# Score masks of a graph attention kernel: two loads and a predicated copy on VectorE in place of two selects and an addition on GpSimd

## Chip, cores and metric
One Trainium2 chip, 8 of its cores. Each core works on 16 of the 128 graphs, on its own; the weights are the same for all. The time is that of the slowest core, in device microseconds (us).

## What is computed
x has 128 graphs of S = 128 nodes with H = 384 features each, adj is the 0/1 adjacency of each graph. Two layers run one after the other, then a residual and a normalisation:

```python
adj_tri = jnp.triu(adj, k=1)
diag_mask = jnp.triu(adj, k=0) - adj_tri
for l in range(2):
    u_left = einsum('bih,bjh->bij', h, einsum('bsh,oh->bso', h, W_left[l])) / temper
    u_right = einsum('bih,bjh->bij', h, einsum('bsh,oh->bso', h, W_right[l])) / temper
    u = u_left * adj_tri + u_left * diag_mask + u_right * swapaxes(adj_tri, 1, 2)
    delta_exp_u = jnp.exp(u) * adj
    attention = delta_exp_u / (sum(delta_exp_u, axis=2, keepdims=True) + 1e-10)
    h_lin = einsum('bsh,oh->bso', h, W_lin[l]) + b_lin[l]
    h = relu(layer_norm(attention @ h_lin, ln_a[l], ln_b[l]))
out = layernorm(x + h)
```

The mask of the scores is thus adj[i, j] on and above the diagonal and adj[j, i] below it, the mask behind the exponential is adj itself.

## The kernel before
A core's 16 graphs are four quads of four graphs. A unit is one layer of one quad; there are 8, in the order of (layer, quad) (0,0), (0,1), (0,2), (1,0), (0,3), (1,1), (1,2), (1,3), called units 0 to 7. So units 0, 1, 2 and 4 are those of the first layer, and each quad's mask is first used there. Products are taken in three passes over a high and a low part of each operand (names ending in _hi and _lo).

On TensorE a unit is: six groups (sides, L454) into a ring of four banks ps_r; two linear products (linear, L487); the scores of four graphs (scores, L501) into ps_u; two more linear products. The context products of a unit (context, L517), attention times linear, come only within the next unit: for a unit of layer 0 behind that unit's groups k = 1, 2, 3 and 5 (context_after, L125). The first of them waits for p_lo of its unit.

Beside it, ScalarE takes the high parts (sides_high L629, linear_high L638, attention_high L657), the exponential (L651), and the high part of the next unit's input, h_hi (L595 to L604); for a unit of layer 1 this input is first made by relu_affine (L606) out of blocks that SyncE has moved. VectorE takes the low part of the groups (sides_low L808), the linear sums (linear_sum L816), the statistics and normalisation of the unit before, the transposes of its result in four pieces (turn_blocks L918), and the scores: select_scores (L833) copies the right scores over the left ones where use_right, a fixed triangle of ones below the diagonal (in the transposed layout), says so; mask_scores (L842) multiplies by masks[.][:, 0, :]; behind the exponential attention (L849) multiplies by masks[.][:, 1, :], and attention_low (L856) leaves p_lo. GpSimd takes the low parts of the input (h_low, L1162) and of the linear products (linear_low, L1167), powers for the deviations (sd), and the masks.

What sets the order is code written out by hand for each engine. On VectorE, in a unit of the loop at L1004: six sides_low with the statistics of the unit before among them, linear_sum 0, the normalisation, linear_sum 1, three transposes (L1041), in unit 0 three weight subtractions (weights_low, L1044), the selection (L1049), the masked product (L1052), the last transpose (L1056), the rest of the attention, and two linear sums. In unit 4, which follows a unit of layer 1, there stand an addition of the residual and four output statistics in front of the selection and four aggregations behind it (L1046 to L1051).

Masks: load_masks (L360) on SyncE loads two tiles for a quad, 128x512 fp32 and 256 KB each: the transposed adjacency into masks[q % 3][:, 1, :], the other into adj_nat, of which there is one only. So the load of the next quad waits until the mask is made (mask_done, L362). On GpSimd make_masks (L1205) selects one triangle of each and adds them into masks[.][:, 0, :]. It runs before the loop for quad 0, at the start of units 1 and 2 for quads 1 and 2, and in unit 4 behind two linear_low for quad 3.

SyncE runs one queue in order. Around the masks it holds: load_masks(0); later weights; load_masks(1), a row table (576 KB), a column table (3 KB) and load_x of unit 2's input (768 KB, L358); load_masks(2); the 16 moves of unit 0's transposed blocks (move_blocks, L380), which wait for the four transposes made in unit 1 and feed relu_affine in unit 2; the input of unit 4.

Of the kernel before, what the change touches and what calls it, by code (L numbers as in the profile page):

```python
# [26 lines left out]
QB = 4  # L27


def gnn_attention_resnorm_kernel(nc, x_nat, x0_t, x_t, adj_pair, w0_blocks, w1_side, w_lin_t, rows, cols, out):  # L30
    fp32, fp32r, bf16, i32 = mybir.dt.float32, mybir.dt.float32r, mybir.dt.bfloat16, mybir.dt.int32
    ALU, ACT = mybir.AluOpType, mybir.ActivationFunctionType

    B, S, H = x_nat.shape
# [9 lines left out]
    NM = 3  # L44
# [20 lines left out]
    def quad(u):  # L65
        return UNITS[u][1]

    def is_unit(u, l=None):
        return 0 <= u < NU and (l is None or layer(u) == l)
# [71 lines left out]
    with ctx:  # L141
# [3 lines left out]
        def sem(name):  # L145
            return ctx.enter_context(nc.semaphore(name))
# [12 lines left out]
        use_right = sb("use_right", [P, QB, S], i32)  # L159
# [26 lines left out]
        masks = [sb(f"masks{n}", [P, 2, QS]) for n in range(NM)]  # L186
# [88 lines left out]
        bias_hi_done, bias_lo_done = sem("bias_hi_done"), sem("bias_lo_done")  # L275
        const_done, right_done = sem("const_done"), sem("right_done")
        w_hi_done, w_lo_done = sem("w_hi_done"), sem("w_lo_done")
        mask_step, mask_done = sem("mask_step"), sem("mask_done")
        h_hi_done, h0_lo_done, h_lo_done = sem("h_hi_done"), sem("h0_lo_done"), sem("h_lo_done")
        g_done, g_hi_done, g_lo_done = sem("g_done"), sem("g_hi_done"), sem("g_lo_done")  # L280
        lin_done, lin_sum_done = sem("lin_done"), sem("lin_sum_done")
# [60 lines left out]
        def _(sp):  # L342
# [17 lines left out]
            def load_masks(q):  # L360
                if q >= 1:
                    sp.wait_ge(mask_done, q)  # L362
                if q >= NM:
                    sp.wait_ge(p_full_done, UNIT_OF[1, q - NM] + 1)
                sp.dma_start(masks[q % NM][:, 1, :], adj_pair[q, :, 1, :]).then_inc(adj_loaded, 16)
                sp.dma_start(adj_nat[:, :], adj_pair[q, :, 0, :]).then_inc(adj_loaded, 16)

            def load_residual(u):
# [420 lines left out]
        def _(dve):  # L789
# [13 lines left out]
            def weights_low(l, kind):  # L803
                dve.wait_ge(w_hi_done, w_steps(l, kind))
                nc.vector.tensor_tensor(w_lo(l, kind), raw_w[kind], w_hi(l, kind).bitcast(fp32),
                                        ALU.subtract).then_inc(w_lo_done, 1)
# [19 lines left out]
            def linear_low_last(b):  # L826
# [3 lines left out]
                nc.vector.tensor_tensor(lin_lo[u % 2][:, b, 0:H], lin_sum(u, b), lin_hi[u % 2][:, b, 0:H].bitcast(fp32),  # L830
                                        ALU.subtract).then_inc(lin_lo_last_done, 1)

            def select_scores(u, i):  # L833

                bs = soft_parts(u)[i]
                sl = slice(score_slot(u, bs.start), score_slot(u, bs.start) + len(bs))
                dve.wait_ge(right_done, 1)
                dve.wait_ge(u_done, QB * u + bs.stop)
                nc.vector.copy_predicated(ps_u[:, sl, 0:S], use_right[:, bs.start:bs.stop, :],
                                          ps_u[:, sl, S:2 * S]).then_inc(u_sel_done, 1)  # L840
# [163 lines left out]
            for u in range(LAST):  # L1004
# [37 lines left out]
                if u == 0:  # L1042
                    for kind in range(3):
                        weights_low(1, kind)  # L1044
                if is_unit(v, 1):
                    add_residual(v, [3])  # L1046
                    for b in range(QB):
                        output_stats(v, b)
# [112 lines left out]
        def _(pool):  # L1161
# [40 lines left out]
                pool.wait_ge(relu_out_done, POOL_RES.index(b) + 1)  # L1202
                nc.gpsimd.tensor_tensor(y[n][:, b, 0:H], y[n][:, b, 0:H], residual(LAST)[:, b, :], ALU.add).then_inc(pool_res_done, 1)

            def make_masks(q):  # L1205

                mask = masks[q % NM]
                pool.wait_ge(adj_loaded, 32 * (q + 1))
                nc.gpsimd.affine_select(out=adj_nat[:, :], in_=adj_nat[:, :], compare_op=ALU.is_gt, fill=0.0,
                                        base=0, pattern=[[0, QB], [1, S]], channel_multiplier=-1).then_inc(mask_step, 1)  # L1210
                nc.gpsimd.affine_select(out=mask[:, 0, :], in_=mask[:, 1, :], compare_op=ALU.is_ge, fill=0.0,
                                        base=0, pattern=[[0, QB], [-1, S]], channel_multiplier=1).then_inc(mask_step, 1)
                pool.wait_ge(mask_step, 2 * (q + 1))
                nc.gpsimd.tensor_tensor(mask[:, 0, :], mask[:, 0, :], adj_nat[:, :], ALU.add).then_inc(mask_done, 1)

            nc.gpsimd.memset(use_right[:, :, :], 1).then_inc(const_done, 1)
            nc.gpsimd.memset(exponents[:, 0, :], 0.5).then_inc(const_done, 1)
            nc.gpsimd.memset(exponents[:, 1, :], -0.5).then_inc(const_done, 1)
            pool.wait_ge(const_done, 3)
            nc.gpsimd.affine_select(out=use_right[:, :, :], in_=use_right[:, :, :], compare_op=ALU.is_gt, fill=0.0,  # L1220
                                    base=0, pattern=[[0, QB], [1, S]], channel_multiplier=-1).then_inc(right_done, 1)
            make_masks(0)

            for u in range(LAST):
                if u >= 1 and is_unit(u, 0) and quad(u) < NM:
                    make_masks(quad(u))
                if is_unit(u - 1, 1):
                    deviation(u - 1, 0)
                    scale_a(u - 1, 0)
                    deviation(u - 1, 1)  # L1230
                    shift_b(u - 1, 0)
                    scale_a(u - 1, 1)
                    shift_b(u - 1, 1)
                h_low(u + 1, 0)
                h_low(u + 1, 1)
                if is_unit(u - 1, 0):
                    deviation(u - 1, 0)
                h_low(u + 1, 2)
                linear_low(u, 0)
                linear_low(u, 1)  # L1240
                if is_unit(u, 0) and quad(u) >= NM:
                    make_masks(quad(u))
                if is_unit(u - 1, 1):
                    output_rstd(u - 1, 0)
                for b in range(2, QB):
                    linear_low(u, b)
# [70 lines left out]
```

## Time and profile before

| what | us |
|---|---|
| median of 3 runs | 226.25 (224.65 to 226.85) |
| profiled execution, whole | 224.4 |
| its span, slowest core | 222.7 (cores 222.0 to 222.7) |
| TensorE matmuls, busy | 208.4 (94%), 1176 of them |
| VectorE busy | 161.1 (72%) |
| ScalarE busy | 112.6 (51%) |
| GpSimd busy | 110.7 (50%) |
| GpSimd's additions of masks (L1214), four | 1.29 each |
| read from memory, written | 12.72 MB, 3.15 MB |

The times of all rows are of the profiled execution, counted from the start of its span. PE is TensorE, DVE VectorE, ACT ScalarE, POOL GpSimd, SPq the queue of SyncE. A row of the timeline gives start, duration, engine, line, operation, output and inputs, shape, and in brackets the time for which the engine had been idle and what ended that. Rows that merge several instructions (x2, x16) give the time from the first start to the last end. Matmuls overlap: their starts tell more than their durations.

### The profile page before, as it was taken

Reading aid. Unit: us, or ns where it says so; the run is one execution under the profiler, and the core shown is the slowest. Engines: PE = TensorE matmul, PEld = TensorE weight load, DVE = VectorE, ACT = ScalarE, POOL = GpSimd, SP = SyncE. Lnnn points to the kernel's source line nnn. Section 1 sums busy time; section 2 is a strip of 40 time slices with the busy share of each in tenths; the row PEclk is TensorE's granted clock in tenths of the full one; section 3 lists DMA queues with packets and bytes.
Section 4 is the critical chain, followed back from the end, with each engine's and each line's share of the span. In section 5 each row is a group of like instructions: output and inputs, shape, how many; then the busy total and the mean of one; then the engine's idle time right before and its main releaser. Section 6 shows DMA issues by size and latency. Waiting matters only on the chain.

```text
span 222.7 us, 3337 instructions; the slowest of 8 cores (222.0 to 222.7 us)
## 1 busy us (share of the span) xinstructions
PE 208.4 (94%) x1176; PEld 186.1 (84%) x1176; DVE 161.1 (72%) x365; ACT 112.6 (51%) x209; POOL 110.7 (50%) x115
## 2 busy tenths in 40 slices
PE   7899999999999999999999999999999999999810
PEld 2488998899888998899888997899888998999600
DVE  0666786469642896469689965669688976989894
ACT  2647716531546426431569218770569228474472
POOL 2006965462342713262339583263229554587882
PEclk9999999999999999999999999999999999999995
DMA  5997850300234003240223002900230063003007
GB/s 152 272 297 240 241 191 0 97 1 0 60 76 151 0 0 82 64 142 0 62 66 113 0 0 67 216 3 3 53 80 10 0 178 109 0 32 112 0 0 283
DMA packets 11248, 19.22 MB, mean 86 GB/s; under 512 B 1760, under 2 KB 8800, under 8 KB 11232
## 3 DMA queue, kind: packets, MB, share of 16 engines
q1 hardware_dynamic: 10944, 18.62, 28.4%
q10 hardware_dynamic: 288, 0.39, 0.8%
q8 instruction: 9, 0.15, 0.3%
q14 instruction: 7, 0.06, 0.1%
HBM read 12.72 MB, written 3.15 MB: 71 GB/s over the span
## 4 chain that ended last, share of the span: by engine, by line
PE 72%; DVE 15%; issue 4%; ACT 4%; DMA 2%; POOL 1%; POOLq 0%; DVEq 0%; ACTq 0%
PE ps_r L438 16%; PE ps_r L437 16%; PE ps_r L436 16%; PE ps_u L436 4%; PE ps_u L437 4%; PE ps_u L438 4%; DVE y L952 2%; PE ps_r L478 2%; DMA z_t<-w_blocks 2%; PE ps_c L436 2%; PE ps_r L472 2%; PE ps_c L438 2%; PE ps_c L437 2%; PE ps_r L475 2%; DVE y L938 2%
## 5 line engine op out<-in xcount | busy, mean ns | idle before, releaser
L813 DVE TENSOR_TENSOR g_lo<-ps_r,g_hi 128x512 fp32r<-128x512 f32 (+1 forms) x54 | 33.5, 626 | 33.7 <-ACT g_hi L635 33.5
L1169 POOL TENSOR_TENSOR lin_lo<-lin,lin_hi 128x384 fp32r<-128x384 f32 x30 | 30.5, 1031 | 46.8 <-ACT lin_hi L645 46.8
L438 PE MATMUL ps_r<-h_hi,ws_lo 128*128 128x512 f32 (+1 forms) x144 | 52.6, 365 | 0.0
L437 PE MATMUL ps_r<-h_lo,ws_hi 128*128 128x512 f32 (+1 forms) x144 | 52.5, 365 | 0.0
L436 PE MATMUL ps_r<-h_hi,ws_hi 128*128 128x512 f32 (+1 forms) x144 | 52.4, 364 | 0.0
L635 ACT ACTIVATE g_hi<-ps_r 128x512 fp32r<-128x512 f32 (+1 forms) x54 | 29.0, 548 | 26.1 <-PE ps_r L438 20.5
L1164 POOL TENSOR_TENSOR h_lo<-h,h_hi 128x512 fp32r<-128x512 f32 x21 | 29.3, 1408 | 20.7 <-ACT h_hi L604 20.7
L645 ACT ACTIVATE lin_hi<-lin 128x384 fp32r<-128x384 f32 x31 | 15.4, 522 | 34.5 <-DVE lin L824 34.5
L438 PE MATMUL ps_r<-wl_hi,h_lo 128*128 128x384 f32 x96 | 32.3, 337 | 0.0
L437 PE MATMUL ps_r<-wl_lo,h_hi 128*128 128x384 f32 x96 | 32.3, 336 | 0.0
L436 PE MATMUL ps_r<-wl_hi,h_hi 128*128 128x384 f32 x96 | 32.3, 336 | 0.0
L438 PEld LDWEIGHTS ps_r<-h_hi,ws_lo 128*128 128x128 f32 x144 | 27.1, 188 | 4.5
L436 PEld LDWEIGHTS ps_r<-h_hi,ws_hi 128*128 128x128 f32 x144 | 27.1, 188 | 3.7
L437 PEld LDWEIGHTS ps_r<-h_lo,ws_hi 128*128 128x128 f32 x144 | 27.1, 188 | 3.7
L436 PE MATMUL ps_u<-g_hi,h_hi 128*128 128x256 f32 x96 | 26.9, 281 | 0.3 <-DVE g_lo L813 0.3
L437 PE MATMUL ps_u<-g_lo,h_hi 128*128 128x256 f32 x96 | 26.6, 277 | 0.0
L438 PE MATMUL ps_u<-g_hi,h_lo 128*128 128x256 f32 x96 | 26.6, 277 | 0.0
L436 PEld LDWEIGHTS ps_u<-g_hi,h_hi 128*128 128x128 f32 x96 | 18.0, 188 | 0.7 <-DVE g_lo L813 0.5
L436 PEld LDWEIGHTS ps_r<-wl_hi,h_hi 128*128 128x128 f32 x96 | 18.0, 188 | 0.1
L437 PEld LDWEIGHTS ps_r<-wl_lo,h_hi 128*128 128x128 f32 x96 | 18.0, 188 | 0.1
L438 PEld LDWEIGHTS ps_u<-g_hi,h_lo 128*128 128x128 f32 x96 | 18.1, 188 | 0.0
L437 PEld LDWEIGHTS ps_u<-g_lo,h_hi 128*128 128x128 f32 x96 | 18.0, 188 | 0.0
(98 smaller groups left out, 380.4 us busy)
## 6 DMA issues: line engine op xcount, KB each, us to landing
h<-z_t SPq DMA_DIRECT2D x64, 48.0 KB, 1.9
h<-x_t SPq DMA_DIRECT2D x3, 768.0 KB, 8.4
x_res<-x_nat SPq DMA_DIRECT2D x3, 768.0 KB, 5.5
out<-y SPq DMA_DIRECT2D x3, 768.0 KB, 4.0
y<-w_lin_t SPq DMA_DIRECT2D x2, 576.0 KB, 7.5
masks<-adj_pair SPq DMA_DIRECT2D x4, 256.0 KB, 3.6
adj_nat<-adj_pair SPq DMA_DIRECT2D x4, 256.0 KB, 4.5
h<-x_t SPq DMA_DIRECT2D x3, 256.0 KB, 6.2
```

Of the source, the lines that this page charges most:

```text
L436: pe.matmul(out_ap, a_hi, b_hi, start=first, stop=False)
L437: pe.matmul(out_ap, a_hi, b_lo, start=False, stop=False)
L438: return pe.matmul(out_ap, a_lo, b_hi, start=False, stop=last)
L472: pe.matmul(o, a_hi, b_hi, start=c == 0, stop=False)
L475: pe.matmul(o, a_lo, b_hi, start=False, stop=False)
L478: last = pe.matmul(o, a_hi, b_lo, start=False, stop=c == HC - 1)
L635: nc.scalar.activation(g_hi[:, m, bs.start:bs.stop, side * S:(side + 1) * S], group_bank(u, k, bs), ACT.Copy).then_inc(g_hi_done, 1)
L645: nc.scalar.activation(lin_hi[u % 2][:, b, 0:H], lin_sum(u, b), ACT.Copy).then_inc(lin_hi_done, 1)
L813: nc.vector.tensor_tensor(g_lo[at], group_bank(u, k, bs), g_hi[at].bitcast(fp32), ALU.subtract).then_inc(g_lo_done, 1)
L938: nc.vector.scalar_tensor_tensor(y[n][:, b, 0:H], y[n][:, b, 0:H], k_ln[n][:, b:b + 1], b_row, ALU.mult, ALU.add).then_inc(affine_done, 1)
L1164: nc.gpsimd.tensor_tensor(split_chunk(h_lo, u, c), h32_chunk(u, c), split_chunk(h_hi, u, c).bitcast(fp32), ALU.subtract).then_inc(h_lo_don ...
L1169: nc.gpsimd.tensor_tensor(lin_lo[u % 2][:, b, 0:H], lin32[:, b, :], lin_hi[u % 2][:, b, 0:H].bitcast(fp32), ALU.subtract).then_inc(lin_lo_ ...
```

## The change
SyncE loads the transposed adjacency into both halves of masks[q % 3], and adj_nat as before: three loads of 256 KB a quad, where there were two. VectorE then writes adj_nat over the first half wherever use_right is set. GpSimd's make_masks goes, with the semaphore between its steps. Values and the use of the masks stay as they are.

```diff
                 if q >= NM:
                     sp.wait_ge(p_full_done, UNIT_OF[1, q - NM] + 1)
-                sp.dma_start(masks[q % NM][:, 1, :], adj_pair[q, :, 1, :]).then_inc(adj_loaded, 16)
+                for side in range(2):
+                    sp.dma_start(masks[q % NM][:, side, :], adj_pair[q, :, 1, :]).then_inc(adj_loaded, 16)
                 sp.dma_start(adj_nat[:, :], adj_pair[q, :, 0, :]).then_inc(adj_loaded, 16)
...
+            def make_masks(q):
+
+                dve.wait_ge(right_done, 1)
+                dve.wait_ge(adj_loaded, 48 * (q + 1))
+                nc.vector.copy_predicated(masks[q % NM][:, 0, :], use_right[:, :, :].rearrange("p b s -> p (b s)"),
+                                          adj_nat[:, :]).then_inc(mask_done, 1)
...
                 if u == 0:
                     for kind in range(3):
                         weights_low(1, kind)
+                if is_unit(u, 0):
+                    make_masks(quad(u))
                 if is_unit(v, 1):
                     add_residual(v, [3])
...
-            def make_masks(q):
-
-                mask = masks[q % NM]
-                pool.wait_ge(adj_loaded, 32 * (q + 1))
-                nc.gpsimd.affine_select(out=adj_nat[:, :], in_=adj_nat[:, :], compare_op=ALU.is_gt, fill=0.0,
-                                        base=0, pattern=[[0, QB], [1, S]], channel_multiplier=-1).then_inc(mask_step, 1)
-                nc.gpsimd.affine_select(out=mask[:, 0, :], in_=mask[:, 1, :], compare_op=ALU.is_ge, fill=0.0,
-                                        base=0, pattern=[[0, QB], [-1, S]], channel_multiplier=1).then_inc(mask_step, 1)
-                pool.wait_ge(mask_step, 2 * (q + 1))
-                nc.gpsimd.tensor_tensor(mask[:, 0, :], mask[:, 0, :], adj_nat[:, :], ALU.add).then_inc(mask_done, 1)
...
-            make_masks(0)
...
-                if u >= 1 and is_unit(u, 0) and quad(u) < NM:
-                    make_masks(quad(u))
...
-                if is_unit(u, 0) and quad(u) >= NM:
-                    make_masks(quad(u))
```

VectorE's row in unit 1 (and word for word in unit 2), from the second linear sum to the end of the attention, before:

```order
L824 TENSOR_TENSOR lin<-ps_r,row_tab 128x384
L923 STREAM_TRANSPOSE z_t<-y 128x3x4x32 x3
L839 COPY_PREDICATED ps_u<-use_right,ps_u 128x4x128
L847 TENSOR_TENSOR ps_u<-ps_u,masks 128x4x128
L923 STREAM_TRANSPOSE z_t<-y 128x3x4x32
L854 TENSOR_TENSOR ps_u<-ps_u,masks 128x4x128
L862 TENSOR_TENSOR p_lo<-ps_u,p_hi 128x512
```

The same place with the change:

```order
L825 TENSOR_TENSOR lin<-ps_r,row_tab 128x384
L931 STREAM_TRANSPOSE z_t<-y 128x3x4x32 x3
L838 COPY_PREDICATED masks<-use_right,adj_nat 128x512
L847 COPY_PREDICATED ps_u<-use_right,ps_u 128x4x128
L855 TENSOR_TENSOR ps_u<-ps_u,masks 128x4x128
L931 STREAM_TRANSPOSE z_t<-y 128x3x4x32
L862 TENSOR_TENSOR ps_u<-ps_u,masks 128x4x128
L870 TENSOR_TENSOR p_lo<-ps_u,p_hi 128x512
```

The copy that makes the mask stands between the third transpose and the selection; all behind it, the last transpose too, comes after it.

SyncE's queue from the loads for quad 1 to the first block moves, before, with what each row waits for:

```order
L365 DMA masks<-adj_pair 128x512 [waits mask_done]
L366 DMA adj_nat<-adj_pair 128x512
L406 DMA row_tab<-rows 128x1152
L407 DMA col_tab<-cols 128x6
L358 DMA h_0<-x_t 128x1536 [waits h0_lo_done,h_hi_done]
L365 DMA masks<-adj_pair 128x512 [waits mask_done]
L366 DMA adj_nat<-adj_pair 128x512
L388 DMA h_1<-z_t 32x384 [waits turned,h_lo_done,h_hi_done]
L388 DMA h_1<-z_t 32x384 x15
```

And with the change:

```order
L366 DMA masks<-adj_pair 128x512 [waits mask_done]
L366 DMA masks<-adj_pair 128x512
L367 DMA adj_nat<-adj_pair 128x512
L407 DMA row_tab<-rows 128x1152
L408 DMA col_tab<-cols 128x6
L358 DMA h_0<-x_t 128x1536 [waits h0_lo_done,h_hi_done]
L366 DMA masks<-adj_pair 128x512 [waits mask_done]
L366 DMA masks<-adj_pair 128x512
L367 DMA adj_nat<-adj_pair 128x512
L389 DMA h_1<-z_t 32x384 [waits turned,h_lo_done,h_hi_done]
L389 DMA h_1<-z_t 32x384 x15
```

The order of the queue is the same but for one load more in each set; mask_done, for which the first of each set waits, now comes from VectorE within the unit before (unit 0 for quad 1, unit 1 for quad 2).

## Rows read from the trace of the kernel before

**Rows 1.** Busy time by stretches: PE, PEld, DVE, ACT, POOL, clock, DMA share, GB/s.
```profile
110.00:135.00 25.00, 25.00 (x139) 22.64 (x138) 20.50 (x45) 12.49 (x23) 16.45 (x17) 1.00 0.15 44
135.00:160.00 25.00, 24.76 (x137) 22.25 (x137) 17.70 (x36) 14.88 (x28) 8.68 (x9) 1.00 0.29 72
```
**Rows 2.** Timeline of TensorE, around the first context products of units 0, 1, 2, 4.
```profile
35.06 0.40 PE L438 MATMUL ps_r<-h_hi,ws_lo 128*128 128x512 f32 x1
35.30 0.34 PE L436 MATMUL ps_c<-lin_hi,p_hi 128*128 128x386 f32 x1
...
60.26 0.34 PE L436 MATMUL ps_c<-lin_hi,p_hi 128*128 128x386 f32 x1
...
85.15 0.34 PE L436 MATMUL ps_c<-lin_hi,p_hi 128*128 128x386 f32 x1
...
135.06 0.40 PE L438 MATMUL ps_r<-h_hi,ws_lo 128*128 128x512 f32 x1
135.70 0.42 PE L436 MATMUL ps_c<-lin_hi,p_hi 128*128 128x386 f32 x1 [0.24 <-issue]
```
**Rows 3.** Timeline of VectorE, unit 4: aggregations, masked product, p_lo.
```profile
130.14 0.37 DVE L967 BATCH_NORM_AGGREGATE mv_o<-stat_o 128x2 f32<-128x6 f32 x4
132.06 0.70 DVE L847 TENSOR_TENSOR ps_u<-ps_u,masks 128x512 f32<-128x512 f32 x1 [1.55 <-POOL masks L1214]
...
134.90 0.69 DVE L862 TENSOR_TENSOR p_lo<-ps_u,p_hi 128x512 fp32r<-128x512 f32 x1 [0.73 <-ACT p_hi L663]
```
**Rows 4.** Timeline of VectorE, unit 0: p_lo.
```profile
33.88 0.69 DVE L862 TENSOR_TENSOR p_lo<-ps_u,p_hi 128x512 fp32r<-128x512 f32 x1 [0.67 <-ACT p_hi L663]
```
**Rows 5.** Timeline of VectorE, unit 1: last transpose, p_lo.
```profile
55.36 0.57 DVE L923 STREAM_TRANSPOSE z_t<-y 128x384 f32<-128x384 f32 x1
...
57.46 0.69 DVE L862 TENSOR_TENSOR p_lo<-ps_u,p_hi 128x512 fp32r<-128x512 f32 x1 [0.67 <-ACT p_hi L663]
```
**Rows 6.** Timeline of VectorE, unit 2: den, three transposes, selection, p_lo.
```profile
75.13 1.24 DVE L894 SCALAR_TENSOR_TENSOR den<-sd,eps_s 128x4 f32<-128x4 f32 x1 [0.63 <-POOL sd L1180]
...
79.10 1.48 DVE L923 STREAM_TRANSPOSE z_t<-y 128x384 f32<-128x384 f32 x3
80.51 0.66 DVE L839 COPY_PREDICATED ps_u<-use_right,ps_u 128x512 f32<-128x512 int32 x1
...
84.12 0.69 DVE L862 TENSOR_TENSOR p_lo<-ps_u,p_hi 128x512 fp32r<-128x512 f32 x1 [0.80 <-ACT p_hi L663]
```
**Rows 7.** Timeline of ScalarE: unit 2's input within unit 1; moved blocks in unit 2.
```profile
41.65 0.62 ACT L604 ACTIVATE h_hi<-h 128x512 fp32r<-128x512 f32 x1
43.33 0.60 ACT L635 ACTIVATE g_hi<-ps_r 128x512 fp32r<-128x512 f32 x1 [1.06 <-PE ps_r L438]
...
45.40 0.60 ACT L635 ACTIVATE g_hi<-ps_r 128x512 fp32r<-128x512 f32 x1 [0.95 <-PE ps_r L438]
...
68.64 0.81 ACT L611 ACTIVATE h<-h,col_tab 128x512 f32<-128x512 f32 x1 [1.95 <-DMA h<-z_t]
```
**Rows 8.** Timeline of SyncE's queue: a mask load, unit 2's input, unit 0's moves.
```profile
22.25 0.33 SPq L365 DMA_DIRECT2D masks<-adj_pair  x1
...
24.50 0.64 SPq L358 DMA_DIRECT2D h<-x_t  x1
...
56.01 11.21 SPq L388 DMA_DIRECT2D h<-z_t  x16
```
**Rows 9.** Timeline of GpSimd: h_lo and lin_lo in unit 2; lin_lo and mask in unit 4.
```profile
75.07 1.29 POOL L1164 TENSOR_TENSOR h_lo<-h,h_hi 128x512 fp32r<-128x512 f32 x1
...
79.82 0.86 POOL L1169 TENSOR_TENSOR lin_lo<-lin,lin_hi 128x384 fp32r<-128x384 f32 x1 [2.49 <-ACT lin_hi L645]
...
127.54 1.94 POOL L1169 TENSOR_TENSOR lin_lo<-lin,lin_hi 128x384 fp32r<-128x384 f32 x2 [2.52 <-ACT lin_hi L645]
...
130.74 1.28 POOL L1214 TENSOR_TENSOR masks<-masks,adj_nat 128x512 f32<-128x512 f32 x1
```
**Rows 10.** Line 358, three loads of 768 KB, landing times; 8.4 is the second load's.
```profile
DMA to landing us min/median/max: 5.0/8.4/11.2
```

More of the change, by code:

```diff
@@ L277, in gnn_attention_resnorm_kernel @@
         w_hi_done, w_lo_done = sem("w_hi_done"), sem("w_lo_done")
-        mask_step, mask_done = sem("mask_step"), sem("mask_done")
+        mask_done = sem("mask_done")
         h_hi_done, h0_lo_done, h_lo_done = sem("h_hi_done"), sem("h0_lo_done"), sem("h_lo_done")
```

## Prediction

> **What bounds the kernel now.** I read the page's busy shares, then the busy time by stretches, then TensorE's timeline for places where a matmul does not follow the last at its usual spacing, and from each such place back to the engine it waited for. TensorE is busy for 94% of the span at a granted clock of 1.00 nearly to the end, and from 135 to 160 us it lacks 0.24 us of 25 [rows 1]. So a unit's side work costs nothing as long as it is done when TensorE wants it; what is late beyond that lengthens the run, as TensorE has no idle time in which to catch up. The place where a mask reaches TensorE is the first context product after a unit, context(u, 0), which stands behind two groups of the next unit and needs p_lo of its own. The one of unit 0 starts 0.24 us after the matmul in front of it (35.06 to 35.30); that of unit 4 starts 0.64 us after (135.06 to 135.70) [rows 2]. There p_lo ended at 134.90 + 0.69 = 135.59 [rows 3], 0.11 us before the product: that is the hand-over. So each unit has in front of TensorE a slack of the product's start, less the end of p_lo, less 0.11:
> unit 0: 35.30 - 34.57 - 0.11 = 0.62 [rows 2, 4]
> unit 1: 60.26 - 58.15 - 0.11 = 2.00 [rows 2, 5]
> unit 2: 85.15 - 84.81 - 0.11 = 0.23 [rows 2, 6]
> unit 4: none, but a stall of 0.64 - 0.24 = 0.40 [rows 2].
> Unit 2 is tighter than unit 1 because ScalarE stood 1.95 us for the block moves of unit 0, which SyncE issues one by one from 56.01 to 67.22 [rows 7, 8]; the work of unit 2 on VectorE, up to its selection at 80.51, follows from that with hardly any idle time.
>
> **The change, part by part.**
> *GpSimd loses twelve instructions*, two selects and an addition (1.28 us) a quad. In units 0 to 2 nobody waits for the result. In unit 4 it counts: the addition ends at 130.74 + 1.28 = 132.02, and the masked product on VectorE starts at 132.06 after 1.55 us of idleness [rows 3, 9]. What is late next there is VectorE's own row, worked out below.
> *VectorE gains four copies, 128x512.* The same operation with its data in PSUM takes 0.66 us, a multiplication of that shape 0.70, and a transpose of 384 elements 1.48 / 3 = 0.49 [rows 3, 6]. With mask and data in SBUF the copy does not occur in the trace: I bound it by 0.49 and 0.70, plus what a GpSimd instruction holds it up. Less than nothing is excluded, as an instruction is added to a row that had no idle time there. On the hold-up: den, 4 elements wide, took 1.24 us from 75.13 and ended at 76.37, while a GpSimd subtraction ran from 75.07 to 76.36 [rows 6, 9]; so VectorE can be kept until GpSimd's instruction ends. In units 1 and 2 the copy comes behind three transposes; in unit 2 these end at 80.58, and GpSimd's subtraction for lin_lo runs from 79.82 to 80.68 [rows 6, 9]: 0.1 to 0.2 us of waiting. I take 0.75 for a copy, with 0.49 and 0.87 as ends.
> The Trainium skill (SBUF — State Buffer, section "Who interferes with whom") says that an instruction of VectorE with two SBUF inputs contends with one of GpSimd that reads SBUF, and that whichever starts first keeps the shared ports for its whole length. The row of den agrees. By that rule the new copy is exposed to GpSimd where the selection, whose data lie in PSUM, is not; a copy that came just behind a GpSimd start would make the sum that of the rival "held up" below.
>
> *Unit 0.* The copy stands in front of the selection, so p_lo would end near 35.3 instead of 34.57, against 0.62 of slack: 0.1 late. VectorE's weight subtractions just before it now meet a GpSimd that is through with its h_lo some 3 us earlier, which may give that back. A GpSimd subtraction in the way (0.97, half of the pair at 127.54 [rows 9]) would cost it all. I take 0, with 0 and +1.1 as ends.
> *Unit 1.* p_lo is 0.75 later against 2.00 of slack: nothing on TensorE. But the last transpose, at 55.36, goes 0.75 later too, and the block moves of unit 0 start behind it [rows 5, 8]. SyncE now also has the three mask loads of quad 2 to issue between the copy's end (some 54.8) and that moment: at 0.33 us each [rows 8] it is through at 55.8, before the transpose (56.7); at 0.70 us each, as the moves are spaced (11.21 / 16 [rows 8]), at 56.9. So the moves start 0.75 late, with 0.49 and 0.95 as ends, and as their issuing paces them, they end as much later.
> *Unit 2.* ScalarE's wait of 1.95 grows by that, and the chain of g_hi, statistics, normalisation, transposes and selection moves with it. The unit's own copy adds another 0.75. So p_lo is 1.50 later against 0.23 of slack: **+1.27** on TensorE, with 0.49 + 0.49 - 0.23 = 0.75 and 0.95 + 0.87 - 0.23 = 1.59 as ends.
> *Unit 4.* The copy follows the second linear sum, near 127.3; then the add of the residual, four statistics, the selection and four aggregations, which ended at 130.51 [rows 3]. With a copy of 0.75 the masked product could start near 131.3, 0.75 before today's 132.06, and the whole stall of 0.40 goes. But GpSimd's pair for lin_lo starts at 127.54 [rows 9] and meets the copy and the residual add, which read two SBUF tiles each. If one of them waits for half an instruction of that pair (0.5), the product starts only 0.25 earlier: I take **-0.25**, with -0.40 (no hold-up) and +0.2 (a hold-up of 0.97) as ends.
> *Loads.* Each quad brings 256 KB more. At the start they are queued behind all that is needed early; I take nothing for that. The loads for quad 1 wait for the mask of quad 0, which is now made at about 31 and no longer by 22.2. Behind them in SyncE's queue stand two small tables and the input of unit 2. This group was issued from 22.25, its last load at 24.50, which landed 8.4 us later, at 32.9 [rows 8, 10]: 10.65 us for 1859 KB. From 31.1, with 2115 KB and in proportion 12.1 us, it lands at 43.2. ScalarE wants it at 41.65 and has 1.06 and 0.95 us of idle time in front of its next two g_hi [rows 7], so that it may come as late as 43.65. Nothing, by a margin of 0.45.
>
> **Sum**, against the profiled execution (224.4 us, of which 222.7 are span and 1.7 lie around it): 0 + 0 + 1.27 - 0.25 + 0 = +1.0, so 225.4. That execution ran 1.85 below the median of the runs shown (226.25); put on the median, 227.2.
>
> **The rivals.**
> *The late input (slower than before by over 1%).* Unit 2's input lands after 43.65; each us beyond that delays unit 1's statistics and transposes, so the moves, so p_lo of unit 2, one for one. For it: the margin is small and extrapolated. Against it: less traffic lies beside the group than at 22. A load of this line took up to 11.2 us [rows 10], 2.8 more than the one used: 46.0, a price of 2.35, and with the forecast's +1.0 the time is 229.6.
> *Hidden after all.* The chain of unit 2 has slack that the rows don't show, and only the gain of unit 4 is left: -0.4, so 225.8. For it: unit 1 hides 2.0. Against it: 0.23 in unit 2, read off two rows.
> *Held up.* In units 1 and 2 the copy comes just behind a GpSimd start and waits for the whole subtraction (0.86): 2 x (0.70 + 0.86) - 0.23 + 0.2 = +3.1, so 229.3. For it: den's row. Against it: GpSimd's instruction was 0.7 us old when the transposes ended, and both follow from the same linear sum.
> *Much faster* would take 2.3 us from TensorE's stalls; the one that hangs on a mask has 0.40.
>
> **How the numbers follow.** Forecast 0.55, late input 0.16, hidden 0.17, held up 0.08, other 0.04. 1% is 2.3 us, about what a measurement of this kernel can tell from no change. Slower by more: the held up case, half of the late input (from 1.3 us beyond its point), and a twentieth of the forecast, whose own ends sum to 0.75 - 0.40 = +0.35 and 1.59 + 0.2 + 1.1 = +2.9: together 0.19. Faster by more: 0.04, where the runs' scatter (224.65 to 226.85) meets the hidden case. Within 1%: 0.77. The range goes from the hidden case less 0.6 of scatter, 225.2, to 229.2, which leaves out the held up case and the far part of the late input.
>
> **What would show it.** In the profile after: copies of 0.5 to 0.9 us; the moves of unit 0 starting between 56.5 and 57; ScalarE's wait for them near 2.7 us; a gap of about 1.3 us in front of context(2, 0), and a smaller one or none in front of context(4, 0). A gap in front of context(0, 0), ScalarE standing for its input for over 2 us near 42, or no gap behind unit 2 would each prove a step wrong.

## The result and the profile after

The changed kernel takes 227.04 us (median of 14 runs, 226.37 to 227.71) against 226.17 us of the kernel before on the same chip (14 runs): a ratio of 1.0052, with a 95% interval of 1.0035 to 1.0070. It is slower by about half a per cent; the medians are 0.87 us apart, which is 0.38% and lies within that interval. In the comparisons below some executions take some 7% longer, with cores of one die or both at a lower granted clock, and all ratios leave these out. The profiled execution took 226.83 us, its slowest core (core 5) a span of 225.1. Rows of after are of that core, where no other is named.

TensorE's timeline at the first context products, which answers to [rows 2]:

```profile
35.00 0.40 PE L439 MATMUL ps_r<-h_hi,ws_lo 128*128 128x512 f32 x1
35.24 0.34 PE L437 MATMUL ps_c<-lin_hi,p_hi 128*128 128x386 f32 x1
...
60.20 0.34 PE L437 MATMUL ps_c<-lin_hi,p_hi 128*128 128x386 f32 x1
...
84.85 0.40 PE L439 MATMUL ps_r<-h_hi,ws_lo 128*128 128x512 f32 x1
85.77 0.42 PE L437 MATMUL ps_c<-lin_hi,p_hi 128*128 128x386 f32 x1 [0.52 <-issue]
...
135.91 0.40 PE L439 MATMUL ps_r<-h_hi,ws_lo 128*128 128x512 f32 x1
136.19 0.42 PE L437 MATMUL ps_c<-lin_hi,p_hi 128*128 128x386 f32 x1
```

Take from each product's start that of the matmul ahead and the usual 0.24 us, and what is left is the gap. Units 0 and 1 have none. In front of context(2, 0) there is a new one, 85.77 - 84.85 - 0.24 = 0.68; in front of context(4, 0) the old 0.40 is down to 0.04 (0.19 or 0.20 on five of the other cores). VectorE's row in the four units, which answers to [rows 3 to 6]:

```profile
24.58 1.35 DVE L806 TENSOR_TENSOR ws_lo<-z_t,ws_hi 128x1152 fp32r<-128x1152 f32 x1
25.85 1.35 DVE L806 TENSOR_TENSOR ws_lo<-x_res,ws_hi 128x1152 fp32r<-128x1152 f32 x1
27.12 1.35 DVE L806 TENSOR_TENSOR wl_lo<-y,wl_hi 128x1152 fp32r<-128x1152 f32 x1
28.39 1.56 DVE L838 COPY_PREDICATED masks<-use_right,adj_nat 128x512 f32<-128x512 int32 x1
...
33.35 0.69 DVE L870 TENSOR_TENSOR p_lo<-ps_u,p_hi 128x512 fp32r<-128x512 f32 x1 [0.66 <-ACT p_hi L664]
...
53.92 0.78 DVE L838 COPY_PREDICATED masks<-use_right,adj_nat 128x512 f32<-128x512 int32 x1
...
56.00 0.57 DVE L931 STREAM_TRANSPOSE z_t<-y 128x384 f32<-128x384 f32 x1
...
58.10 0.69 DVE L870 TENSOR_TENSOR p_lo<-ps_u,p_hi 128x512 fp32r<-128x512 f32 x1 [0.67 <-ACT p_hi L664]
...
80.67 0.77 DVE L838 COPY_PREDICATED masks<-use_right,adj_nat 128x512 f32<-128x512 int32 x1
...
84.98 0.69 DVE L870 TENSOR_TENSOR p_lo<-ps_u,p_hi 128x512 fp32r<-128x512 f32 x1 [0.80 <-ACT p_hi L664]
...
127.93 0.75 DVE L838 COPY_PREDICATED masks<-use_right,adj_nat 128x512 f32<-128x512 int32 x1
128.57 1.37 DVE L960 SCALAR_TENSOR_TENSOR y<-y,x_res 128x384 f32<-128x384 f32 x1
...
132.58 0.67 DVE L855 TENSOR_TENSOR ps_u<-ps_u,masks 128x512 f32<-128x512 f32 x1
```

Three of the four copies take 0.75 to 0.78 us. The one of unit 0 took 1.56, beside a pair of GpSimd subtractions (next fence), and yet p_lo of unit 0 ends at 34.04, against 34.57 before [rows 4]: the three weight subtractions ahead of it take 1.35 each. In the kernel before, the second and third of them started while GpSimd's h_lo and lin_lo were under way and took longer; VectorE there (core 6):

```profile
25.91 2.45 DVE L805 TENSOR_TENSOR ws_lo<-x_res,ws_hi 128x1152 fp32r<-128x1152 f32 x1
28.29 2.17 DVE L805 TENSOR_TENSOR wl_lo<-y,wl_hi 128x1152 fp32r<-128x1152 f32 x1
```

and GpSimd there:

```profile
22.18 4.96 POOL L1164 TENSOR_TENSOR h_lo<-h,h_hi 128x512 fp32r<-128x512 f32 x3
27.11 4.07 POOL L1169 TENSOR_TENSOR lin_lo<-lin,lin_hi 128x384 fp32r<-128x384 f32 x2
```

In unit 4 the masked product no longer waits for a mask, but the residual add in front of it took 1.37 instead of 0.54, beside GpSimd's lin_lo. GpSimd's row after, which answers to [rows 9]:

```profile
27.17 3.46 POOL L1179 TENSOR_TENSOR lin_lo<-lin,lin_hi 128x384 fp32r<-128x384 f32 x2 [3.59 <-ACT lin_hi L646]
...
128.24 2.42 POOL L1179 TENSOR_TENSOR lin_lo<-lin,lin_hi 128x384 fp32r<-128x384 f32 x2 [2.52 <-ACT lin_hi L646]
```

The third subtraction starts at 27.12, 0.05 us ahead of that pair, and is not held up; the pair is, and takes 3.46 where the one in unit 4 took 1.94 before [rows 9].

SyncE's queue after, which answers to [rows 8]:

```profile
29.97 0.80 SPq L366 DMA_DIRECT2D masks<-adj_pair  x2
...
32.32 0.39 SPq L358 DMA_DIRECT2D h<-x_t  x1
54.72 0.80 SPq L366 DMA_DIRECT2D masks<-adj_pair  x2
55.57 0.43 SPq L367 DMA_DIRECT2D adj_nat<-adj_pair  x1
56.66 10.71 SPq L389 DMA_DIRECT2D h<-z_t  x16
```

ScalarE's row after, which answers to [rows 7]:

```profile
41.75 0.63 ACT L605 ACTIVATE h_hi<-h 128x512 fp32r<-128x512 f32 x1
43.27 0.60 ACT L636 ACTIVATE g_hi<-ps_r 128x512 fp32r<-128x512 f32 x1 [0.89 <-PE ps_r L439]
...
68.81 0.81 ACT L612 ACTIVATE h<-h,col_tab 128x512 f32<-128x512 f32 x1 [2.18 <-DMA h<-z_t]
```

The loads of quad 1 move from 22.25 to 29.97, the input of unit 2 with them. Issued at 32.32, it lands at 41.66; line 358's three loads, the second of which it is:

```profile
DMA to landing us min/median/max: 4.9/9.3/12.0
```

So h_hi, at 41.75, starts as soon as its input is there. On core 2 it stood idle for it:

```profile
42.32 0.63 ACT L605 ACTIVATE h_hi<-h 128x512 fp32r<-128x512 f32 x1 [0.28 <-DMA h<-x_t]
```

No core has a gap in front of context(1, 0) from that. The block moves of unit 0 start 0.65 later (56.01 to 56.66) and their issuing ends 0.15 later (67.22 to 67.37); ScalarE waits 2.18 for them instead of 1.95.

None of that explains the other end of the span. SyncE's last stores, in the kernel before (core 6):

```profile
219.86 0.85 SPq L429 DMA_DIRECT2D out<-y  x2
```

and after (core 5):

```profile
220.36 2.36 SPq L430 DMA_DIRECT2D out<-y  x2
```

The last two issues take 2.36 us instead of 0.85. From VectorE's end to the end of the span it is 4.26 us on this core (225.1 - 220.84) and 2.35 before (222.7 - 220.35). Windows of the DMA view (queue, kind: packets, MB, share of 16 engines) show what lies there. Before, core 6, from 222.5 to 224.5 (the span ends at 222.7):

```profile
q14 instruction: 1, 0.01, 1.0%
```

After, core 5, from 220 to 222.7:

```profile
q1 hardware_dynamic: 392, 0.53, 53.7%
q14 instruction: 1, 0.01, 4.6%
```

and from 222.7 to 224.5:

```profile
q1 hardware_dynamic: 160, 0.22, 33.2%
```

The last instruction fetch, one packet of 8 KB in queue q14, started at 224.10 before, when the span was over. After, it starts at 220.63, 0.27 us behind the start of the last stores' issue, and lasts 1.97 us; 160 packets of the stores move only after it.

### The profile page after: what moved, and what is told of

Its sections match the earlier page's. It is cut to its first block, busy times and chain, and to the rows that moved or that the text cites. A ratio compares the mean times of both kernels' runs of the same rounds, so it can differ in the third digit from the quotient of the medians.

```text
span 225.1 us, 3337 instructions; the slowest of 8 cores (223.3 to 225.1 us)
## 1 busy us (share of the span) xinstructions
PE 209.6 (93%) x1176; PEld 185.8 (83%) x1176; DVE 162.9 (72%) x369; ACT 112.7 (50%) x209; POOL 99.1 (44%) x103
## 3 DMA queue, kind: packets, MB, share of 16 engines
q1 hardware_dynamic: 11520, 19.67, 31.1%
HBM read 13.77 MB, written 3.15 MB: 75 GB/s over the span
## 4 chain that ended last, share of the span: by engine, by line
PE 70%; DVE 15%; issue 4%; ACT 4%; DMA 3%; POOL 1%; SPq 0%; POOLq 0%; DVEq 0%; ACTq 0%
PE ps_r L439 16%; PE ps_r L438 16%; PE ps_r L437 16%; PE ps_u L437 4%; PE ps_u L438 4%; PE ps_u L439 4%; DMA h<-x_t 3%; DVE y L960 2%; PE ps_c L437 2%; PE ps_c L439 2%; PE ps_c L438 2%; DVE y L946 2%; PE ps_r L479 2%; PE ps_r L473 2%; PE ps_r L476 2%
## 5 line engine op out<-in xcount | busy, mean ns | idle before, releaser
L1174 POOL TENSOR_TENSOR h_lo<-h,h_hi 128x512 fp32r<-128x512 f32 x21 | 28.8, 1382 | 42.6 <-ACT h_hi L605 42.6
```

The lines of the kernel that those rows point to most:

```text
L1174: nc.gpsimd.tensor_tensor(split_chunk(h_lo, u, c), h32_chunk(u, c), split_chunk(h_hi, u, c).bitcast(fp32), ALU.subtract).then_inc(h_lo_don ...
```

## The experiments

For all of them three numbers are read from each of the eight cores' traces: the gap in front of context(2, 0), the gap in front of context(4, 0), and the tail, from VectorE's end to the end of the span. Before, their medians are 0.00, 0.41 and 2.52 us (the tail 2.32 to 2.60); after, 0.88 (0.62 to 1.55), 0.19 (0.03 to 0.21) and 2.85 (2.73 to 4.26). Spans are read to 0.1 us, so a tail is good to 0.05.

### Which part of the change costs

*The loads alone.* The kernel before with the second load of the transposed adjacency, GpSimd's selects kept.

```diff
-                sp.dma_start(masks[q % NM][:, 1, :], adj_pair[q, :, 1, :]).then_inc(adj_loaded, 16)
+                for side in range(2):
+                    sp.dma_start(masks[q % NM][:, side, :], adj_pair[q, :, 1, :]).then_inc(adj_loaded, 16)
...
-                pool.wait_ge(adj_loaded, 32 * (q + 1))
+                pool.wait_ge(adj_loaded, 48 * (q + 1))
```

> The kernel before with nothing but the third load of 256 KB a quad (GpSimd waits for it and writes over it). Theory: nothing on TensorE's path, ratio 0.999 to 1.001, gap of 0.4 us in front of context(4, 0) as before, none in front of context(2, 0). Rival (the additional load delays the first loads of inputs, or a later one): the ratio is 1.003 to 1.006, and the time is lost before 35 us.

Measured: ratio 0.9998 (0.9972 to 1.0025); gaps 0.00 and 0.39, tail 2.41 (medians). The 256 KB more a quad cost nothing. That they come later with the change, as the mask does, this run does not have: it issues the input of unit 2 at 24 to 27 us by core, where before did at 23 to 25.

*The copies alone.* The kernel before with a copy of that shape into a spare tile, in the place that the change uses in units 1 and 2.

```diff
+            def spare_copy(q):
+                dve.wait_ge(right_done, 1)
+                dve.wait_ge(mask_done, q + 1)
+                nc.vector.copy_predicated(spare[:, :], use_right[:, :, :].rearrange("p b s -> p (b s)"),
+                                          masks[q % NM][:, 1, :])
...
+                if u in (1, 2):
+                    spare_copy(quad(u))
```

> The kernel before, with a copy under the same triangle into a tile that nobody reads, in units 1 and 2 at the places of the change; loads and GpSimd's masks as before. Theory: the gap in front of context(2, 0) comes as with the change, 0.6 to 1.5 us by core, unit 4's gap of 0.4 stays: 0.9 to 1.2 us above before, ratio 1.004 to 1.0055, the worst of all. Rival (the copies are hidden, loads or the emptier GpSimd do it): ratio 0.999 to 1.001.

Measured: ratio 1.0072 (1.0044 to 1.0100); gap at context(2, 0) 0.68 (0.20 to 1.37), at context(4, 0) 0.33, tail 3.01 (2.77 to 3.71). The new gap comes from the copies, without any other part of the change. The time is above what was expected: the tail is longer by some 0.5, and in unit 6 VectorE stands 0.37 us longer in front of p_lo, on every core (more on this at the four memsets below).

*The copies of units 1 and 2 earlier.* The changed kernel, with these two copies moved up in VectorE's row, ahead of the transposes.

```diff
+                    if u in (1, 2) and k == 3:
+                        make_masks(quad(u))
...
-                if is_unit(u, 0):
+                if is_unit(u, 0) and u not in (1, 2):
```

> The changed kernel with the copies of units 1 and 2 moved up VectorE's row to behind the fourth group (k = 3), where it idles 1.45 us. Theory (the copies make unit 2's p_lo late twice, once through the block moves): the moves start near 56.0 again, no gap in front of context(2, 0), unit 4's gap stays small (0.05 to 0.2 instead of 0.4): 0.2 to 0.4 us below the kernel before, ratio 0.998 to 0.999. Rival (the third load, or later loads, cost the time): the gap or another one stays, ratio 1.003 to 1.006 as with the change.

Measured: ratio 1.0019 (0.9983 to 1.0055); gaps 0.00 on all cores and 0.05, tail 3.37 (2.77 to 4.05). Both gaps went as expected and the time did not: the tail had grown by 0.85 us.

*Unit 4 alone.* The kernel before, with quad 3 alone made by the second load and the copy.

```diff
-                sp.dma_start(masks[q % NM][:, 1, :], adj_pair[q, :, 1, :]).then_inc(adj_loaded, 16)
+                for side in ((0, 1) if q == NQ - 1 else (1,)):
+                    sp.dma_start(masks[q % NM][:, side, :], adj_pair[q, :, 1, :]).then_inc(adj_loaded, 16)
...
+                if is_unit(u, 0) and quad(u) >= NM:
+                    make_mask_dve(quad(u))
```

> The change for quad 3 alone (unit 4): three loads and a copy there, GpSimd makes the masks of quads 0 to 2 as before. Theory: only the gain is left: the gap of 0.4 us in front of context(4, 0) falls to 0.05 to 0.2, nothing in front of context(2, 0): 0.2 to 0.35 us below before, ratio 0.9985 to 0.999. Rival (the gain does not reach the end, since the tail on VectorE bounds it): ratio 1.000, with the gap gone all the same.

Measured: ratio 1.0035 (1.0007 to 1.0062); gaps 0.00 and 0.20 (0.03 to 0.20), tail 2.60, 4.02 on one core. The stall of unit 4 went down by 0.2 as expected, but the time went up. With one copy more in VectorE's row the last fetch starts 0.3 to 1.2 us ahead of the span's end on seven cores, and 2.4 ahead on the one with the long tail. This does not account for all of the 0.35%; the rest stays unexplained.

### What the gap of unit 2 is made of

*Unit 1's copy earlier, unit 2's in its place.* As above, with `u in (1,)`. So the block moves start as before, and unit 2's own copy stays.

> The changed kernel with unit 1's copy alone moved up behind the fourth part of the unit's loop, so that the last transpose and the block moves of unit 0 start as before; unit 2's copy stays in front of its selection. Theory (unit 2's gap is the sum of late moves and its own copy, less a slack of 0.23): gap before context(2, 0) 0.4 to 0.65 us on every core, ScalarE's wait for the moves 1.9 to 2.2. Rival (the gap is the moves' alone and unit 2's own copy is hidden): gap 0 to 0.1. Second rival (own copy alone): gap as in the changed kernel, 0.6 to 1.5.

Measured (one execution, 226.12 us): gap 0.11 (0 to 0.37). Smaller than expected, and none of the three cases as written. The expectation had taken ScalarE's wait at 1.9 to 2.2 us; it was 1.19 to 1.86.

*Unit 2's copy earlier, unit 1's in its place.* With `u in (2,)`: late moves, no copy of its own.

> The changed kernel with unit 2's copy alone moved up behind the fourth part of the unit's loop; unit 1's stays, so that the last transpose and the block moves of unit 0 start late. Theory, from the runs so far: without its own copy in front of the selection, unit 2 gives a gap before context(2, 0) of ScalarE's wait for the moves less 2.19 us (nothing below that), core by core within 0.1; the waits are 2.1 to 3.2 as in the changed kernel, so the gap is 0 to 1.0. Rival (the own copy is what costs, the moves don't): gap 0 on all cores even where ScalarE waits over 2.4.

Measured (one execution, 225.49 us): as the theory says, core by core. TensorE on core 4, the matmul ahead and the product:

```profile
84.58 0.40 PE L439 MATMUL ps_r<-h_hi,ws_lo 128*128 128x512 f32 x1
85.63 0.42 PE L437 MATMUL ps_c<-lin_hi,p_hi 128*128 128x386 f32 x1 [0.66 <-issue]
```

and ScalarE's wait for the moves there:

```profile
69.37 0.82 ACT L612 ACTIVATE h<-h,col_tab 128x512 f32<-128x512 f32 x1 [3.01 <-DMA h<-z_t]
```

3.01 - 2.19 = 0.82 forecast, and 85.63 - 84.58 - 0.24 = 0.81 read. All cores of four kernels (ScalarE's wait for the moves / gap, us; of before the wait / the slack that was left in front of the product, worked out as in the prediction):

| core | 0 | 1 | 2 | 3 | 4 | 5 | 6 | 7 |
|---|---|---|---|---|---|---|---|---|
| before | 1.79 / slack .40 | 1.33 / .84 | 1.76 / .42 | 1.89 / .30 | 1.91 / .28 | 1.75 / .44 | 1.95 / .23 | 1.74 / .44 |
| unit 2 earlier | 2.07 / 0 | 1.75 / 0 | 2.15 / 0 | 1.67 / 0 | 3.01 / .81 | 1.73 / 0 | 2.33 / .12 | 2.00 / 0 |
| unit 1 earlier | 1.71 / .23 | 1.35 / 0 | 1.68 / .17 | 1.27 / 0 | 1.77 / .29 | 1.50 / .05 | 1.86 / .37 | 1.19 / 0 |
| the change | 3.18 / 1.55 | 2.24 / .73 | 2.33 / .83 | 2.42 / .94 | 2.56 / 1.06 | 2.18 / .69 | 2.90 / 1.40 | 2.12 / .62 |

In the first two lines wait and slack sum to 2.19, or the gap is the wait less 2.19 (within 0.02); in the last two it is the wait less 1.50 (within 0.13). (The same 1.50, within 0.03, holds on every core of the other versions with unit 2's copy in its place.) So the copy in unit 2 costs 2.19 - 1.50 = 0.69, nearly its whole length, and beyond the slack each us that ScalarE waits longer for the moves costs a us as well. That the waits are longer because of unit 1's copy, and not by chance, the profiles of all versions show: their median is 2.04 to 2.38 in the six with that copy in its place, and 1.48 to 1.77 in the eight others. The median wait went from 1.77 to 2.37: +0.60 for the late moves. With the median slack of before, 0.41: 0.60 + 0.69 - 0.41 = 0.88, the median gap.

### What the tail is made of

*Four inert memsets.* The kernel before, no mask work moved, with four memsets of one column ahead of VectorE's first operands, into a tile that nothing reads.

```diff
...
+            for k in range(4):
+                nc.vector.memset(spare[:, 2 * k:2 * k + 1], 0.0)
```

> The kernel before with four memsets of one column added at the start of VectorE's row, into a tile that nothing reads: 279 rows on VectorE instead of 275, no mask work moved. Theory F (what the changed kernel loses behind VectorE's last instruction comes from its VectorE program having more instructions, which puts the last instruction fetch of queue q14 beside the issue of the last store): from VectorE's end to the end of the span 2.7 to 4.3 us on most cores instead of 2.3 to 2.6, last fetch within 1 us of the last store's issue; no gap before context(2, 0), 0.4 before context(4, 0); ratio 1.001 to 1.003. Rival G (the tail is longer because of the mask loads or copies themselves): tail 2.3 to 2.6, ratio 0.999 to 1.001.

Measured: ratio 1.0057 (1.0029 to 1.0085), more than either theory gave; gaps 0.01 and 0.40 as before; tail 2.95 (2.74 to 3.47), with the last fetch 0.2 to 0.5 us behind the start of the last stores' issue. The rival falls: four instructions that do nothing, done in VectorE's idle time at the start, cost about as much as the change. The tail is some 0.45 of it. Another 0.36 lies in unit 6, on every core: VectorE is idle for 1.09 us there in front of p_lo, where it is for 0.73 before, and the context products of unit 6 come as much later. VectorE on core 4, and the p_hi that the profile names:

```profile
183.43 0.69 DVE L863 TENSOR_TENSOR p_lo<-ps_u,p_hi 128x512 fp32r<-128x512 f32 x1 [1.09 <-ACT p_hi L664]
...
182.37 0.60 ACT L664 ACTIVATE p_hi<-ps_u 128x512 fp32r<-128x512 f32 x1 [0.83 <-DVE ps_u L855]
```

It is not p_hi that VectorE waits for: that ended at 182.97, 0.46 us before p_lo started, where 0.10 is usual (183.33 to 183.43 on core 4 before). The same idle time, 1.10, stands on all cores of the copies alone, and in none of the other versions, the changed kernel included. These two are the ones with 446 instructions on VectorE in the trace (its waits counted). The cause of this second part stays open.

*Fewer instructions on VectorE.* Six memsets of the pad columns go from VectorE to GpSimd, in the version with both copies earlier, and in the changed kernel.

```diff
-                nc.vector.memset(lin_hi[n][:, :, H:H + 1].bitcast(fp32), 1.0)
...
+                nc.gpsimd.memset(lin_hi[n][:, :, H:H + 1].bitcast(fp32), 1.0)
...
```

> The changed kernel with the copies of units 1 and 2 moved up behind the fourth part of the unit's loop (as in the run with both early), and the six memsets of the pad columns at the start moved from VectorE to GpSimd: 273 rows on VectorE. Theory F: tail back to 2.3 to 2.6 us, gap before context(2, 0) 0 to 0.1, before context(4, 0) 0.03 to 0.2 instead of 0.4; ratio 0.998 to 0.999. Rival G: tail as with both early, 2.8 to 4.0, ratio 1.000 to 1.003.

> The changed kernel with nothing but the six memsets of the pad columns moved from VectorE to GpSimd: 273 rows on VectorE. Theory F: tail 2.3 to 2.6 us, gap before context(2, 0) still 0.6 to 1.5, before context(4, 0) 0.03 to 0.2; ratio 1.002 to 1.005. Rival G: tail 2.7 to 4.3 as in the changed kernel, ratio 1.005.

Measured, with both copies earlier: ratio 1.0028 (1.0004 to 1.0051), tail 4.36 (4.03 to 4.45) on seven cores and 2.38 on one; with the change: ratio 1.0068 (1.0042 to 1.0093), tail 2.31 to 2.64 on five cores and 3.74 to 4.43 on three. The tail did not come back as theory F had it. The last fetch no longer lies beside the last store's issue: it starts 1.6 to 2.7 us behind VectorE's end, and there it meets the end of the stores on ten of these sixteen cores. With both copies earlier, core 0, the DMA view from 219.5 to 222.2:

```profile
q1 hardware_dynamic: 619, 0.83, 84.1%
```

and from 223.1 to 224 (in between nothing moves):

```profile
q14 instruction: 1, 0.01, 2.8%
q1 hardware_dynamic: 1, 0.00, 0.1%
```

The stores are issued at the usual pace here, and all their packets but one have moved by 222.2. The one that is left, of 4 bytes, starts at 223.60, when the fetch that started at 223.19 has taken its 0.41 us; the span ends at 225.0. What kept that packet from 222.2 to 223.19, with nothing else moving, the trace does not show. On the seven cores with the long tail the fetch starts 1.7 to 2.7 us ahead of the span's end; on the eighth, 0.2 behind it.

*Forty memsets.* If the place of the fetch decides, it can also be moved away: the changed kernel, the same with forty inert memsets, and the version with both copies earlier with forty.

> The changed kernel as it is, beside the versions below, so that they are compared on one chip. Both theories: ratio 1.005 to 1.008, gap before context(2, 0) 0.6 to 1.5 us, before context(4, 0) 0.03 to 0.2, from VectorE's end to the end of the span 2.7 to 4.3 with the last instruction fetch of queue q14 within 1 us of the last store's issue.

> The changed kernel with forty memsets of one column, into a tile that nothing reads, at the start of VectorE's row (where it waits some 4 us for the first operands). Theory F (what counts is where the last fetch falls, not how many instructions there are): the last fetch comes several us ahead of the last store's issue, the tail is 2.3 to 2.6 us again, the gap before context(2, 0) stays at 0.6 to 1.5; ratio 1.001 to 1.004, 0.4 to 1.0 us below the changed kernel. Rival G2 (every instruction added to VectorE costs, as the four memsets cost 0.57%): above the changed kernel, ratio 1.008 or more.

> The same forty memsets in the version with the copies of units 1 and 2 moved up. Theory F with the unit theory: no gap before context(2, 0), 0.03 to 0.2 before context(4, 0) instead of 0.4, tail 2.3 to 2.6; ratio 0.998 to 0.9995. Rival G2: ratio 1.003 or more.

Measured on one chip:

| kernel | ratio to before (95%) | gap unit 2 | gap unit 4 | tail, median (range) | last fetch ahead of the span's end | mean span of a core |
|---|---|---|---|---|---|---|
| before | 1 | 0.00 | 0.41 | 2.52 (2.32 to 2.60) | none (1.1 to 1.4 behind it) | 222.51 |
| the change | 1.0063 (1.0030 to 1.0096) | 0.58 | 0.11 | 2.81 (2.71 to 3.60) | 2.9 to 3.8 | 223.37 |
| the change, forty | 1.0032 (0.9998 to 1.0065) | 0.76 | 0.12 | 2.46 (2.34 to 2.66) | 12.7 to 13.6 | 222.99 |
| both earlier, forty | 0.9996 (0.9957 to 1.0035) | 0.00 | 0.05 | 2.41 (2.32 to 2.67) | 12.8 to 13.4 | 222.34 |

(The gaps and tails are of the profiled executions, of before those of its own profile; the last column is a mean over the cores of all compared runs.) Forty more instructions take 0.38 us off a core's mean span, where four more had added 1.09 (223.44 against 222.35). So the rival that each instruction costs is excluded (it had asked for a ratio of 1.008 or more), and the tail goes with the place of the fetch. In the changed kernel with forty, core 7, the last fetch lies between 205 and 212, where SyncE issues nothing; the DMA view of that window:

```profile
q14 instruction: 1, 0.01, 0.5%
```

The last stores are back at 0.85 there:

```profile
220.28 0.85 SPq L431 DMA_DIRECT2D out<-y  x2
```

The last version is the best found, with no gap in unit 2, the smaller one in unit 4 and the short tail. It can't be told from the kernel before: 0.17 us less in a core's mean span, and an interval that holds 1.

## Why the prediction came out as it did

The forecast was 227.2 us, +1.0 on the kernel before; measured were 227.04 and +0.87 (+1.2 by the ratio of 1.0052), and a ratio of 1.0063 where it was measured again beside other versions. That the sum comes so close is luck in part: one of its terms is too large by about as much as a term that it lacks.

- **Unit 0, 0: held.** The copy was held up, to 1.56 us, beyond the 0.87 of its range and within the hold-up by a whole GpSimd subtraction that was the far end here. What paid for it on the core shown is what the prediction named: GpSimd was through with h_lo when the weight subtractions came, and they got 1.9 us shorter. Cores differ (on two of the eight the subtractions had not been held up before, and on three the third took 2.17 after, with a copy of 1.41), but none has a gap. The rule of the Trainium skill that the prediction cites (SBUF — State Buffer, "Who interferes with whom") agrees with these rows: behind the start of a GpSimd subtraction the copy took twice its 0.77, and without GpSimd at h_lo a subtraction of 2.45 took 1.35.
- **Unit 1: held for the start, not for the end.** Nothing on TensorE, and the moves start 0.69 us later on every core, counted from context(1, 0) (3.55 ahead of it instead of 4.25). That their issuing paces them so that they end as much later is not what the core shown has: 10.71 us for sixteen instead of 11.21, an end 0.15 later. By core the sixteen took 10.09 to 11.21 before and 10.68 to 11.74 after. Over the eight cores ScalarE's wait grew by 0.60 (medians) where 0.75 was taken.
- **Unit 2, +1.27: too large.** The gap came in the place and for the two reasons that were given, at 0.88 (0.58 when measured again). The mis-sized part is the slack: 0.23 was read off the slowest core of before, which has the smallest of the eight; their median is 0.41. The rest is the moves' 0.15 and the copy's 0.06. The prediction took one core's slack as the kernel's.
- **Unit 4, -0.25: held.** The gap went from 0.41 to 0.19 (0.11 when measured again). From context(3, 0) to context(4, 0) it is 25.38 us on all eight cores, within 0.01, against 25.59: 0.21 less, also where the gap itself reads 0.04. As foreseen one of VectorE's two instructions there, the residual add, was held up by GpSimd's lin_lo, by 0.83 us.
- **Loads, 0: held.** That the added bytes cost nothing is shown by the run with the loads alone; that the late input does not, by the changed kernel itself. It was estimated at 43.2 and landed at 41.66 (by core, 40.63 to 42.62). The estimate in proportion to the bytes is nearly what came, 11.7 us from 29.97 where 12.1 was taken; most of the rest is the group's start, 1.1 earlier than the 31.1 assumed. h_hi started as the input landed here, and stood 0.28 for it on core 2, all before the 43.65 up to which the prediction saw no price.
- **Missing: the tail, +0.3 to +0.5.** The prediction had nothing behind VectorE's last instruction. The medians give +0.33 and +0.29, the means over the cores (2.48 to 3.15) more, and on the slowest core it is 1.9.

Together, by medians: 0.88 - 0.22 + 0.33 = +0.99. (With the gap of unit 2 come another 0.07 us before context(3, 0), 25.03 from context(2, 0) instead of 24.96, which stand in no term.) Of the rivals, the late input did not come, as the latest core had it 1 us ahead of 43.65, nor did the copies held up by GpSimd in units 1 and 2 (0.78 and 0.77 there). "Hidden after all" has the gain of unit 4 right and the rest wrong: the gap of unit 2 is on every core.

## What to carry to other kernels

Where a wait is to be priced against a slack, read the slack on all cores, and the wait that sets it as well: here wait plus slack was 2.19 us on each of them, which gives the price of every edit in that chain. An instruction put in front of others on a full engine is paid where the last of these is waited for, which may be a unit later; the same instruction some places earlier in the same row was free. And when a change of under 1% adds or takes instructions, compare the end of the span, from the last computing instruction on, before any of its time is put down to what the change does: inert instructions in that engine's row are the control.

## What the runs showed of the hardware beyond that

- The last instruction fetch of a core, one 8 KB packet, moves with the number of instructions in VectorE's program, and the end of the span with it. With 442 of them in the trace, waits counted (before, loads alone), it starts 3.5 to 4.0 us behind VectorE's end; with 444 (unit 4 alone, the two with moved pads) 1.6 to 2.7 behind; with 446 and 450 mostly 0.1 to 0.4 ahead; with 490 (forty memsets) 10 to 11 ahead. It took 0.31 us in its fastest cases and up to 1.97. Where it falls beside the last store's issue, the tail grows with its length: with both copies earlier, fetches of 0.31, 0.69, 1.16, 1.28, 1.55 and 1.83 us have tails of 2.77, 2.97, 3.36, 3.38, 3.73 and 4.05.
- In the three versions with 444 the tail has two values for much the same place of the fetch. On eleven of their cores a last 4-byte packet of the stores starts only when the fetch is done, and the tail is 3.7 to 4.5 us; on thirteen all packets had started before the fetch, and it is 2.3 to 2.9. What decides between them is not shown. Behind the end of the span, or some 13 us ahead of it, the fetch costs nothing. Why it takes up to six times as long in some cases, and whose program that block is, no run here tells.
- One wait that the change does not touch has two values on the cores of every version, and is worth 0.5 to 0.6 us at VectorE's end. Near 208 us VectorE's var_o and an addition of GpSimd start within 0.02 us of each other, and var_o, 128x4, takes either some 0.16 us or some 0.88, to the end of the addition. The kernel before, core 2 and core 6:

```profile
208.14 0.16 DVE L974 TENSOR_SCALAR var_o<-mv_o 128x4 f32<-128x4 f32 x1
208.13 0.90 POOL L1191 TENSOR_TENSOR y<-y,row_tab 128x384 f32<-128x384 f32 x1
...
208.51 0.88 DVE L974 TENSOR_SCALAR var_o<-mv_o 128x4 f32<-128x4 f32 x1
208.50 0.86 POOL L1191 TENSOR_TENSOR y<-y,row_tab 128x384 f32<-128x384 f32 x1
```

  Seven of the eight cores have 0.88 in the profile before, three in the one after; so single profiles of a core can differ by that much whatever was changed.
- The predicated copy of 128x512 with mask and data in SBUF took 0.75 to 0.78 us undisturbed, against 0.66 with its data in PSUM [rows 6], and 1.41 to 1.57 beside GpSimd in unit 0.
